# Shifted feature factors by two transfers a slot instead of three, one of them issued by ScalarE, and a new order at the ends of the groups

**Profiler page.** One profiled execution on the slowest core, in us unless ns is written; L12 is line 12 of the kernel. 1 busy time (PEld: TensorE's weight loads), 2 busy tenths in 40 slices (PEclk: granted clock), 3 DMA queues, 4 the chain that ended last, 5 costly groups with the idle time before them and its releaser, 6 DMA issues.

```text
span 545.4 us, 14347 instructions
## 1 busy us (share of the span) xinstructions
PE 464.2 (85%) x5907; PEld 320.7 (59%) x5907; DVE 361.9 (66%) x880; ACT 210.7 (39%) x441; POOL 59.9 (11%) x88
## 2 busy tenths in 40 slices
PE   7989779789979889898978679786578799999996
PEld 3555444347922229695634345564267676799995
DVE  0469997799759997556338958992682547224574
ACT  1136812336585425415444434341033452334410
POOL 0010021104106000020000000010002210100012
PEclk9999998989988999998789889898768989999998
DMA  8999000000020000006666654544000440000001
GB/s 256 429 415 209 2 1 2 0 1 1 2 79 1 0 1 2 1 1 168 164 176 166 183 164 126 141 120 157 2 4 5 158 154 1 1 1 1 2 1 43
DMA packets 14624, 45.56 MB, mean 84 GB/s; under 512 B 3600, under 2 KB 6288, under 8 KB 13664
## 3 DMA queue, kind: packets, MB, share of 16 engines
q1 hardware_dynamic: 14560, 44.65, 26.4%
HBM read 25.17 MB, written 0.59 MB: 47 GB/s over the span
## 4 chain that ended last, share of the span: by engine, by line
PE 48%; DVE 30%; issue 10%; ACT 5%; DMA 2%; SPq 2%; POOL 1%; DVEq 1%; ACTq 0%; POOLq 0%
PE ps L658 6%; PE ps L1086 5%; PE ps L643 5%; PE ps L683 4%; PE ps L788 4%; DVE regA L1925 3%; PE ps L1098 3%; DVE regA L1905 2%; PE ps L1051 2%; DMA regA<-in_patches 2%; SPq L320 2%; PE ps L805 2%; DVE HA L1537 2%; DVE lower L1991 2%; PE ps L950 2%
## 5 line engine op out<-in xcount | busy, mean ns | idle before, releaser
L1925 DVE TENSOR_TENSOR regA<-regW 128x768 f32<-128x768 f32 x48 | 45.5, 955 | 18.6 <-DMA regW<-regW 17.9
L788 PE MATMUL ps<-regW 128*128 128x384 f32 x96 | 45.4, 581 | 2.1 <-DVE hscs L1941 1.3
L1905 DVE COPY_PREDICATED regA<-ball,ps 128x768 f32<-128x768 int32 x45 | 40.6, 1002 | 4.5 <-ACT ball L1259 4.5
L1285 ACT ACTIVATE regW<-ps 128x384 f32<-128x384 f32 x48 | 23.6, 492 | 50.6 <-PE ps L788 34.9
L805 PEld LDWEIGHTS ps<-regA 128*32 128x32 f32 x1152 | 19.0, 117 | 26.1 <-DVE regA L1925 20.0
L2149 DVE TENSOR_TENSOR regA<-ps,regA 128x512 f32<-128x512 f32 x16 | 11.1, 692 | 34.2 <-ACT regA L1422 34.2
L1495 POOL TENSOR_TENSOR rstd<-rstd,mhalf 128x1 f32<-128x1 f32 x36 | 21.1, 585 | 111.2 <-DVE rstd L1837 90.7
L805 PE MATMUL ps<-regA 128*32 128x65 f32 x1152 | 23.1, 233 | 11.9 <-DVE regA L1925 11.8
L723 PE MATMUL ps<-ohs,regA 128*128 128x384 bf16 x96 | 25.9, 354 | 7.7 <-DVE regA L1905 1.4
L683 PE MATMUL ps<-ball,regW 128*128 x256 | 30.8, 280 | 1.0 <-DVE ball L1910 0.6
L1228 ACT ACTIVATE ball<-ps 128x128 f32 x80 | 22.2, 278 | 24.5 <-PE ps L683 15.9
(11 more groups left out here) (322 smaller groups left out, 940.1 us busy)
## 6 DMA issues: line engine op xcount, KB each, us to landing
regW<-regW SPq DMA_DIRECT2D x48, 192.0 KB
regW<-regW SPq DMA_DIRECT2D x48, 189.0 KB
regW<-in_w SPq DMA_DIRECT2D x3, 2048.0 KB, 8.7
regW<-in_wd SPq DMA_DIRECT2D x1, 4096.0 KB, 18.8
regW<-in_wu SPq DMA_DIRECT2D x1, 4096.0 KB, 29.0
regA<-in_tab SPq DMA_DIRECT2D x2, 1024.0 KB, 18.5
regA<-in_patches SPq DMA_DIRECT2D x1, 1296.0 KB, 10.0
regW<-in_qkw SPq DMA_DIRECT2D x1, 1024.0 KB, 5.2
```

The lines of the kernel that those rows point to most:

```text
L788: post(nc.tensor.matmul(unit_at(n, 0, 384), w_heads[:, i % 2 * NH + i // 2, :], xT[:, a * 128:b * 128], start=True, stop=True), "unit_ps")
L1285: nc.scalar.activation(h[:, 0:384], unit_at(n, 0, 384), ACT.Relu).then_inc(S["relu_done"], 1)
L1905: post(nc.vector.copy_predicated(dst, m.unsqueeze(1).to_broadcast([128, 2, 384]), src), "tab_used")
L1925: post(nc.vector.tensor_tensor(featT[:, r % 6, :, :, 0 if side else 33:32 if side else 65], a, b, ALU.mult), "feat_done")
```

**Old kernel.**

| What | Value |
|---|---|
| Time, median of three runs | 553.3 us (546.86 to 554.02) |
| Profiled execution | 547.23 us, span 545.4 us |
| TensorE matmul, VectorE, ScalarE busy over the span | 464.2, 361.9, 210.7 us |
| 253 to 283 us (slots of the first group) | TensorE 24.22, VectorE 14.20, ScalarE 15.68 us of 30, DMA 0.63, clock 0.83 |
| 323 to 370 us (slots of the last group) | TensorE 39.90, VectorE 38.71, ScalarE 19.16 us of 47 |
| 370 to 387 us (after the last slot) | TensorE 12.99, VectorE 2.89, ScalarE 1.91 us of 17 |
| 387 to 420 us (the last group's systems) | TensorE 21.35, VectorE 21.81 us of 33 |

**Task.**

```python
def _dpfp(x):                       # x: 64 values of one head
    x = jnp.concatenate([jax.nn.relu(x), jax.nn.relu(-x)], axis=-1)
    x = jnp.concatenate([x * jnp.roll(x, i, axis=-1) for i in range(1, N_ROLL + 1)], axis=-1)  # N_ROLL = 2
    return x / x.sum(-1, keepdims=True)
...
q, k = _dpfp(q), _dpfp(k)
denominator = jnp.einsum('lbhd,lbhd->lbh', jnp.cumsum(k, axis=0), q)[..., None]
def step(W, inp):                   # over the tokens of one head
    qt, kt, vt, bt = inp
    v_old = jnp.einsum('bhd,bhde->bhe', kt, W)
    W = W + jnp.einsum('bhd,bhe->bhde', kt, bt * (vt - v_old))
    return (W, jnp.einsum('bhd,bhde->bhe', qt, W))
...
out = SCALE * out / (denominator + EPS)
attn_out = jnp.einsum('lbe,de->lbd', out, W_o)
```

**Patch.** The rows of the weights are put in another order (even values, the first value, odd values, the rest), so that every factor but one is the next partition: `turned` is the tile shifted by one partition (127 of them in one transfer of SyncE), and its last partition is a single row, issued by ScalarE behind its two Relu copies, after a wait for them. The negated rows of the weights move with the order.

At the ends of the groups, query_sums and group_scales of VectorE go behind the second product of the next group; TensorE's first coupling of a group is spread over two slots instead of three, and ends before the slots do; after the last slot TensorE transposes the query sums before it couples rows, and VectorE begins the last group's system before it waits for the coupling of the group before. The load of w1 waits for all outputs of the attention instead of the last product, and w3 follows it at once.

```diff
@@ SyncE
                     sp.wait_ge(S["relu_done"], 2 * k + 2)
-                    load(dst[HD:2 * HD, :], src[0:HD, :], name)
-                    load(dst[0:HD - 1, :], src[1:HD, :], name)
-                    load(dst[HD - 1:HD, :], src[2 * HD - 2:2 * HD - 1, :], name)
-                sp.wait_ge(S["feat_done"], SLOTS)
+                    load(dst[0:127, :], src[1:128, :], name)
+                sp.wait_ge(S["o_ps"], 2 * NT)
                 load(w1, A["w1"], "in_ffn2")
-                sp.wait_ge(S["e_ps"], NT)
                 load(w3, A["w3"], "in_ffn2")
                 sp.wait_ge(S["y_ps"], NT)
                 load(w2, A["w2"], "in_ffn2")
@@ TensorE
-                if g == 1 and i >= 13:
-                    couple_halves(0, 8 * (i - 13), 8 * (i - 13) + 8)
-                if g == 2 and i >= 14:
-                    couple_halves(1, 8 * (i - 14), 8 * (i - 14) + 8)
+                if g and i >= 14:
+                    couple_halves(g - 1, 12 * (i - 14), 12 * (i - 14) + 12)
             query_sums(2, 1)
-            couple_halves(1, 16, 24)
             gram(2, NH - 1)
+            query_sums_T(2, 1)
+            couple_rows(1, 0, 8)
             outputs_T(2)
-            couple_rows(1, 0, 8)
-            query_sums_T(2, 1)
             couple_rows(1, 8, 16)
@@ ScalarE
-            wrapped = w_heads[:, :, 2 * HD - 2:2 * HD]
+            wrapped = w_heads[:, :, 32:65]
...
                 nc.scalar.activation(h[:, 384:768], unit_at(n, 0, 384), ACT.Relu, scale=-1.0).then_inc(S["relu_done"], 1)
+                act.wait_ge(S["relu_done"], 2 * k + 2)
+                act.dma_start(turned[k % RING][127:128, :], h[32:33, :]).then_inc(S[f"turned{k % RING}"], 16)
...
+            copy_pairs(1)
             copy_sums(2, 1)
-            copy_pairs(1)
             copy_gram(2, NH - 1)
@@ VectorE
-                dve.wait_ge(S[f"turned{k % RING}"], 48 * (k // RING + 1))
+                dve.wait_ge(S[f"turned{k % RING}"], 32 * (k // RING + 1))
...
-                    if g and i == 0:
-                        query_sums(g - 1, 1)
...
                     product(g * 2 * NH + i)
-                    if g and i == 0:
+                    if g and i == 1:
+                        query_sums(g - 1, 1)
                         group_scales(g - 1)
...
-            couple_halves(1)
             query_sums(2, 1)
             group_scales(2)
             decayed_gram(2)
             to_lanes(2)
-            solve_rows(1, 5)
+            solve_rows(1, 3)
+            couple_halves(1)
             scaled_values(2, 0)
             scaled_values(2, 1)
+            solve_rows(3, 5)
+            add_projected(2)
             solve_rows(5, 8)
-            add_projected(2)
             causal_scores(2)
+            norm_affine(2)
             solve_rows(8, 10)
-            norm_affine(2)
+            last_norm(2)
             solve_rows(10, 12)
-            last_norm(2)
             outputs(3)
@@ weights
-    turns = np.concatenate([q, np.roll(q, -2)])
+    turns = np.concatenate([q[0::2], q[:1], q[1::2], q[1:]])
```

**After the run.** Slower: a run takes 110.4% more time than it did.

The kernel takes 1159.57 us in the median (1159.53 to 1161.13) against 551.93 us before: 2.1045 times as long, with a 95% interval of 2.0892 to 2.1198. The forecast was 537 us.

What follows compares the result with a forecast made beforehand. SyncE's issue queue was taken to bound the first group's slots, and VectorE's chain of the last group the end. Gains of 11, 3 and 2 us took 553.3 - 16 = 537 us, between 527 and 547.

Steps and rivals of the forecast that it cites:

- a gain of 11 us after the last slot: After the last slot: the last group's system begins near 375.5 instead of 387.24 us, counted as 11 us.
- 3 in the first group: First group's slots: SyncE drops to one issue, ScalarE pays copies, wait and issue; 14 slots at 0.2 us give 3 us.
- 2 at the head of the last: Last group's start: products ahead of the query sums fill about 2 us of the 7.2 us wait.
- strongest way to a slower kernel: 32 later slots: ScalarE's wait and issue add 19 us, back-to-back loads 4 us; 565 us; slower by over 2%: chance 0.04.

**Why the prediction was wrong.**

**The main cause.** The forecast was a gain of 16 us, and the kernel became 2.1 times as slow, 1159.6 us against 551.9, because one transfer of 127 rows is carried by one DMA engine instead of up to 16. Its 381 KB then take 15.4 us a slot, at 25 GB/s and a DMA share of 0.07, and the 48 slots, which do nothing else of that length, take 747 us instead of 126. What shows it: with 126 rows in the transfer and the last row in another the kernel took 539.7 us (one run); with 64 and 63 rows 544.9 us; with 96 and 31 rows 639.9 us, at 4.5 us a slot, which 31 + 6 rows on one engine take at 0.121 us each; and with 127 rows in two halves of the columns 1186.3 us. The traces show it packet by packet, too: beside its rows a transfer of 127 has a single packet of 4 bytes, where one of 126 has 14 and two of 64 and 63 have 25, and in the slots of the changed kernel one packet is under way in 97% of the time. The counts 127 and 31 have no divisor but one and themselves; 126, 96, 64 and 63 have one from 9 to 16.

The Trainium skill (DMA: Bandwidth & Descriptors, "Why a DMA increments its semaphore by 16 and not by 1") states the rule: a transfer runs on the largest number of engines up to 16 that divides the size of its slowest dimension on both sides, and 127 partitions make it one. The traces agree: the packets of 4 bytes are as many as these engines, 25 (16 + 9) for 64 and 63 rows, 17 (16 + 1) for 96 and 31, 14 for 126 and one for 127.

**The step that failed.** The prediction, a gain of 11 us after the last slot, 3 in the first group and 2 at the head of the last, took SyncE's cost as a number of issues, 0.604 us each, and so read "three transfers become one" as a gain. It put the time that the bytes of the new transfer take at nothing, without a reason. The transfers of the kernel before had 64, 63 and one row, so their 0.604 us was a price for those shapes, and not for any transfer; the one of 127 rows measured 15.4 us. Its strongest way to a slower kernel, ScalarE's issue in 32 slots and loads of the last layer's weights back to back, 565 us, isn't what happened: the issue measured 0.504 us, and the experts' matmuls waited 0.5 us in all, as before.

**What held.** After the last slot the direction was right. In the changed kernel as timed, the last group's system starts 3.3 us after the last product instead of 17.0 us, and the rest of the kernel after that product is 8.9 us shorter (166.2 against 175.1 us); 11 us had been forecast. That gain is worth little beside the 622 us by which the slots grew (747 against 126). It is also helped by the slow slots: TensorE had stood idle for 12.5 us when the last product came, and had nothing left to do.

**What the sum was worth without the fault.** Two runs come close to the kernel that the forecast had in mind, with two transfers of SyncE a slot where it had one. With 64 and 63 rows the kernel took 544.9 us against 552.7 of the kernel before on the same chip (ratio 0.984, interval 0.978 to 0.990), some 8 us less where 16 had been forecast; with 126 rows and one it took 539.7 us, in one run. The profiled executions differ by less (spans of 544.5 us with 64 and 63 rows and 545.4 us before), so their traces show which terms came, and not where the 8 us of the medians lie.

The largest term, 11 us after the last slot, came in part. From the last product to the end are 170.4 us with 64 and 63 rows and 166.6 with 126 and one, against 175.1 before. The timeline with 64 and 63 rows, after the slots:

```profile
373.15 0.96 DVE L1922 TENSOR_TENSOR regA<-regW 128x768 f32<-128x768 f32 x1
...
373.87 1.96 PE L894 MATMUL ps<-rk,ball 32*32 32x65 f32 x64
...
377.57 0.66 PE L842 MATMUL ps<-ball 32*32 32x16 f32 x34 [0.92 <-issue]
...
378.16 2.79 PE L814 MATMUL ps<-regA 128*32 128x384 f32 x16
...
380.72 1.53 PE L803 MATMUL ps<-regA 128*32 128x65 f32 x48
...
382.18 0.90 PE L822 MATMUL ps<-cst,regW 128*128 128x128 f32 x3
...
383.12 0.17 DVE L1938 TENSOR_SCALAR hscs<-ps 128x12 f32<-128x12 f32 x1 [6.15 <-PE ps L822]
...
383.97 0.96 DVE L1965 TENSOR_TENSOR ball<-regW,hscs 128x768 f32<-128x768 f32 x1
```

The first row is the last product. The system starts 9.9 us after it ends (383.97 - 374.11), where 17.0 had been and some 5 were forecast, because VectorE still waits 6.15 us for the query sums. The prediction had them begin almost at once. But TensorE still has outputs (L894) and the last half of the coupling of the group before (L842) to do, a part of which the new order had moved ahead of them. So they begin 4.1 us after the product (378.16). And the sums, the Gram matrix and the transposition (L814, L803, L822) take 4.9 us of TensorE where 3.5 were counted; the granted clock was 0.64 in the 13 us after the product, against 0.82 in those of the kernel before.

The 3 us of the first group came, and were lost again at the head of the next one. In the timelines from 280 to 297 us, the first two rows are the first group's last product and the next group's third product in the kernel before, the others come from the kernel with 64 and 63 rows:

```profile
285.73 0.96 DVE L1925 TENSOR_TENSOR regA<-regW 128x768 f32<-128x768 f32 x1 [3.15 <-DMA regW<-regW]
...
292.84 0.95 DVE L1925 TENSOR_TENSOR regA<-regW 128x768 f32<-128x768 f32 x1
```
```profile
282.36 0.96 DVE L1922 TENSOR_TENSOR regA<-regW 128x768 f32<-128x768 f32 x1 [0.70 <-DMA regW<-regW]
...
287.61 0.16 DVE L1938 TENSOR_SCALAR hscs<-ps 128x12 f32<-128x12 f32 x1
...
287.83 1.55 PE L786 MATMUL ps<-regW 128*128 128x384 f32 x2 [2.35 <-DVE hscs L1938]
...
289.17 3.84 PE L828 MATMUL ps<-vbw,regW 128*128 128x512 f32 x6
...
292.26 0.69 DVE L1957 TENSOR_TENSOR attw<-ps,hscs 128x512 f32<-128x512 f32 x1 [3.84 <-PE ps L828]
...
294.06 0.95 DVE L1922 TENSOR_TENSOR regA<-regW 128x768 f32<-128x768 f32 x1
```

The group's last product starts 3.4 us earlier (282.36 against 285.73), but the third product of the next group 1.2 us later (294.06 against 292.84). In between, TensorE's next projection (L786) waits 2.35 us for VectorE's query sums (L1938), which the change had moved behind the second product, and VectorE then stands still for 3.84 us until TensorE has made the values (L828), which took 3.84 us where they had taken 2.74. The head of the last group shows the same: its first product starts 5.3 us earlier than before (323.15 against 328.45), its third 2.8 us later (336.29 against 333.51). With 126 rows and one the lead is gone at both places, too. In all, the slots from the first transfer to the end of the last product take 128.4 us against 125.7. So the forecast added up gains that stood in front of a wait. How much of the loss is the moved query sums and how much the clock was not separated by a run.

**What to carry to other kernels.**

Count rows before you merge transfers: one of 127 rows held its queue for 15.4 us, where two of 64 and 63 took 0.62 us each in the median. Such a count has no large divisor up to 16; the runs show it for 127 and for 31. Where a shift by one leaves 127 rows, give one row to a second transfer or cut at 64. And count a gain only as far as the next wait: what a stretch gains can be lost when the work behind it waits for something that was moved later, as 3.4 us were here. A DMA share near one sixteenth together with a queue whose issue takes as long as the transfer is the mark of it in a profile; here these were 0.07 and 15.4 us.

**What the runs showed of the hardware.**

- One DMA engine carries rows of 3 KB from SBUF to SBUF at 0.121 us each (15.4 us for 127; the median packet of a row took 0.124 us), 25 GB/s. Halving the row to 1.5 KB costs 4% (8.0 us for 127 rows, twice).
- A second transfer of 127 rows doesn't take a second engine: two in a row share one (8.0 us each, one after the other, share 0.07).
- The issue of a transfer can hold its queue while earlier transfers are under way: the first of the 48 took 0.731 us, the second 5.1 us, the median 15.4 us. A long issue in a trace can thus be the transfer's own time.
- A single row of 3 KB goes out in 32 packets, 16 of 192 bytes and 16 of 4 bytes. Whole rows go as packets of 3072 bytes, and beside them are 25 of 4 bytes for transfers of 64 and 63 rows, 17 for 96 and 31, 14 for 126 and one for 127.
